# A decoder layer: GpSimd splits half of the query weights, and output weights load into their final place

**Profile.** How to read it: one execution, slowest core, us unless ns; L and a number is a source line. 1 busy time by engine, 2 the same in 40 slices (tenths; PEclk the granted TensorE clock), 3 DMA queues, 4 the chain that set the end, 5 groups by cost and what they waited for, 6 DMA issues and landing times.

```text
span 147.1 us, 2507 instructions; the slowest of 8 cores (144.6 to 147.1 us)
## 1 busy us (share of the span) xinstructions
PE 133.3 (91%) x841; PEld 90.8 (62%) x841; DVE 108.1 (73%) x217; ACT 88.0 (60%) x301; POOL 27.5 (19%) x29
## 2 busy tenths in 40 slices
PE   6489999999999999999999899769999998998950
PEld 2258878863435444454442587569899887896940
DVE  4299995552238757875799999999799866769761
ACT  3396937564857888689295345736549489631201
POOL 8400062300014000000000009523225112200101
PEclk9959999999999999999999999968999999999996
DMA  3899999999999999999625999870000000000002
GB/s 66 239 336 282 346 336 330 339 356 336 260 210 372 312 361 298 373 330 301 218 118 214 276 283 334 259 281 9 0 0 2 0 4 0 2 0 0 4 0 71
DMA packets 8510, 28.90 MB, mean 196 GB/s; under 512 B 1841, under 2 KB 2993, under 8 KB 5810
## 3 DMA queue, kind: packets, MB, share of 16 engines
q1 hardware_dynamic: 8208, 28.56, 59.9%
q10 hardware_dynamic: 290, 0.19, 0.5%
HBM read 28.48 MB, written 0.26 MB: 195 GB/s over the span
## 4 chain that ended last, share of the span: by engine, by line
PE 62%; DVE 15%; issue 9%; DMA 5%; SPq 3%; ACT 2%; POOLq 1%; POOL 0%; DVEq 0%; ACTq 0%
PE ps L898 15%; PE ps L1043 11%; PE ps L1120 8%; PE ps L1174 7%; DMA raw<-in_wqkv 5%; PE ps L940 5%; DVE low L699 4%; PE ps L1029 3%; PE ps L1151 3%; PE ps L914 3%; PE ps L1060 3%; SPq L278 3%; PE ps L1001 2%; DVE low L591 2%; PE ps L1003 2%
## 5 line engine op out<-in xcount | busy, mean ns | idle before, releaser
L330 POOL TENSOR_TENSOR small<-small 128x4 f32<-128x4 f32 (+1 forms) x12 | 16.9, 1409 | 99.0 <-DVE small L776 66.3
L1120 PE MATMUL ps<-high,x1T 128*128 128x512 f32 x64 | 24.1, 421 | 1.1 <-DVE low L699 0.7
L699 DVE TENSOR_TENSOR low<-raw,high 128x2048 fp32r<-128x2048 f32 x8 | 18.3, 2289 | 0.2
L1043 PE MATMUL ps<-raw,vTx 128*64 128x512 f32 x64 | 17.0, 616 | 0.0
L451 ACT ACTIVATE prob<-ps,small 128x256 f32<-128x256 f32 x32 | 14.7, 482 | 1.3 <-DVE small L655 1.3
L914 PE MATMUL ps<-high,xs 128*128 128x512 f32 x40 | 13.6, 405 | 2.0 <-ACT high L378 2.0
L1120 PEld LDWEIGHTS ps<-high,x1T 128*128 128x128 f32 x64 | 12.6, 197 | 3.9 <-issue 1.7
L662 DVE COPY probT<-ps 128x512 f32<-128x512 f32 x8 | 5.5, 690 | 11.8 <-PE ps L898 11.8
L378 ACT ACTIVATE vw<-ps 128x512 fp32r<-128x512 f32 x16 | 9.6, 608 | 6.2 <-PE ps L1043 6.2
L1174 PE MATMUL ps<-vw,xprobT 128*128 128x256 f32 x96 | 13.2, 288 | 0.0
L1120 PE MATMUL ps<-low,x1T 128*128 128x512 f32 x32 | 13.0, 405 | 0.0
(11 more groups left out here) (149 smaller groups left out, 264.1 us busy)
## 6 DMA issues: line engine op xcount, KB each, us to landing
raw<-in_woT SPq DMA_DIRECT2D x8, 1024.0 KB, 13.3
raw<-in_wqT SPq DMA_DIRECT2D x8, 1024.0 KB, 7.3
raw<-in_wqkv SPq DMA_DIRECT2D x12, 256.0 KB, 7.8
raw<-in_wvT SPq DMA_DIRECT2D x2, 1024.0 KB, 11.2
raw<-in_wkT SPq DMA_DIRECT2D x2, 1024.0 KB, 15.9
raw<-in_wout SPq DMA_DIRECT2D x1, 1024.0 KB, 11.3
raw<-in_baseT SPq DMA_DIRECT2D x1, 1024.0 KB, 10.9
xraw<-in_xT SPq DMA_DIRECT2D x2, 256.0 KB, 6.2
```

The costliest lines, as they stand in the source:

```text
L330: return nc.gpsimd.tensor_tensor(dst, src, cols(MHALF, n), ALU.pow)
L699: tt(low[s][:], raw[s][:], high[g % HI_SLOTS][:].bitcast(F32), ALU.subtract).then_inc(wq_lo, 1)
L1043: last = mm(ps[XS * i:XS * (i + 1), vw_bank(p), :], key_of(vTx, g), raw[(WO0 + g) % SLOTS][:, 2 * (p % 2) + i], start=True, stop=True)
L1120: last = mm(ps[:, g % 2, :], x1T[a][:, k], w[:, k], start=first and n == 0, stop=final and n == len(ks) * len(passes) - 1)
```

**Old kernel.**

| | before |
|---|---|
| median of 3 runs (lowest to highest) | 149.53 us (149.24 to 149.62) |
| profiled execution, its time / its span | 149.01 us / 147.1 us |
| busy share of the span: PE, DVE, ACT, POOL | 91%, 73%, 60%, 19% |
| share of the chain that ended last: PE, DVE, issue, DMA | 62%, 15%, 9%, 5% |
| load of a 1 MB query chunk, issue to landing, median | 7.3 us |

**Computes.**

```python
x = layernorm(x + self_attention(x))      # 32 heads of 16, causal, rope
# cross attention to 64 context rows, 32 query heads of 128, 8 key and value heads
q = rmsnorm(x @ q_proj_w.T, q_norm_w)     # q_proj_w: 4096 x 512, 8 chunks of 512 outputs
k = rmsnorm(ctx @ k_proj_w.T, k_norm_w)
v = ctx @ v_proj_w.T
p = softmax(q @ k.T / sqrt(128) + mask)
x = layernorm(x + (p @ v) @ o_proj_w.T)   # o_proj_w: 512 x 4096
x = layernorm(x + base(x) + lora_experts(x))   # 2 of 8 gates
```

**Change tried.** The output weights `woT` get their own 8 KB places, where the products `vw` made from them are written later, instead of passing through the raw slots. The query chunks get ten slots and a wide one, and their loads are spread between those of `woT`: chunks 0 to 3 are loaded during the projections and the attention, chunk 4 after the last attention scores, 5 to 7 after query rounds 0 to 2. GpSimd splits chunks 0 to 3 after it has added the output bias to the residual. VectorE splits chunk 4 at the start and in round 1 of the queries, and 5 to 7 with the subtraction in halves, for which TensorE waits half by half. ScalarE no longer copies chunk 2. The context keys are transposed and copied in attention round 2 (PSUM bank 1) instead of after the attention. The base weights of the last part are loaded once the output product is done. Some small tiles move.

```diff
+CV_SLOTS, CK_SLOTS, OUT_SLOT = (3, 4), (5, 6), 5
+WQ_SLOTS = ((0, 7), (1, 8), (2, 9), (3, 4), (10, 6), (0, 7), (1, 8), (2, 9))
+BASE_SLOTS = (5, 4)
+BY_POOL, EARLY = 4, 5
...
+        wo = [at(f"wo{g}", 80 + 8 * g, [P, KC, 512], F32) for g in range(XG)]
...
+            load_wo(0)
+            sp.wait_ge(qkv_mm, 2)
+            load_wq(0)
+            load_wo(1)
+            sp.wait_ge(s_lo, 4)
+            sp.dma_start(xres[:], x).then_inc(d_late, 16)
...
+            sp.wait_ge(qkv_mm, 3)
+            load_wq(1)
+            sp.wait_ge(rope_done, 3)
+            load_wo(2)
+            sp.wait_ge(qkv_mm, 5)
+            load_wq(2)
+            load_wo(3)
+            sp.wait_ge(cv_mm, 1)
+            load_wq(3)
+            sp.wait_ge(stk_mm, FILLS)
+            for g in (4, 5):
+                load_wo(g)
+            sp.wait_ge(ck_mm, 1)
+            load(OUT_SLOT, wout.rearrange("(k p) n -> p k n", p=P), d_wout)
+            load_wo(6)
+            sp.wait_ge(ck_tr, 1)
+            load_wo(7)
+            sp.wait_ge(s_mm, UNITS)
+            load_wq(4)
             sp.wait_ge(o_mm, 1)
+            load(BASE_SLOTS[0], baseT, d_base)
+            for g in range(EARLY, XG):
+                sp.wait_ge(q_mm, g + 1 - EARLY)
+                load_wq(g)
...
+            def split_queries(g):
+                raw_slot, high_slot = WQ_SLOTS[g]
+                pool.wait_ge(d_wq[g], 16)
+                pool.wait_ge(*((qkv_mm, 2), (qkv_mm, 3), (qkv_mm, 5), (cv_mm, 1))[g])
+                nc.gpsimd.tensor_copy(part[high_slot][:], raw[raw_slot][:]).then_inc(wq_hi, 1)
+                pool.wait_ge(wq_hi, g + 1)
+                minus(part[raw_slot][:], raw[raw_slot][:], part[high_slot][:]).then_inc(wq_lo, 1)
+
             pool.wait_ge(ck_ms, 1)
             root(cols(KR, 4), cols(KMS, 4), 4).then_inc(ck_r, 1)
             pool.wait_ge(d_late, 16 * N_LATE)
             nc.gpsimd.tensor_tensor(xres[:], xres[:], outbs[:], ALU.add).then_inc(o_res, 1)
+            for g in range(BY_POOL):
+                split_queries(g)
...
-            chunk_here(act, WQ0 + WQ_BY_ACT)
-            act.wait_ge(qkv_mm, 5)
-            copy(high[WQ_BY_ACT % HI_SLOTS][:], raw[(WQ0 + WQ_BY_ACT) % SLOTS][:]).then_inc(wq_hi_act, 1)
             att_columns(W8 - 1)
             vw_high(VW_AFTER[1])
-            keys_out()
...
-                if u == UNITS - 2:
-                    wq_high(0)
-                if u == UNITS - 1:
-                    wq_low(0)
             att_rows(W8 - 1)
             vw_low(VW_AFTER[0])
-            wq_high(1)
             vw_low(VW_AFTER[1])
...
-            wq_low(1)
             spread(0, cen1[:])
...
-            wq_low(2)
...
+            wq_high(4)
             for i in range(XG):
...
-                if HI_SLOTS <= i + 2 < XG:
-                    wq_high(i + 2)
-                    wq_low(i + 2)
+                if i == 1:
+                    wq_low(4, 0)
+                    wq_low(4, 1)
+                if i == 2:
+                    wq_high(5)
+                if i == 3:
+                    wq_low(5, 0)
+                if i == 4:
+                    wq_high(6)
+                if i == 5:
+                    wq_low(6, 1)
+                if i == 6:
+                    wq_low(7, 0)
                 if i >= 2:
                     cross_norm(i - 2)
+                if i == 3:
+                    wq_low(5, 1)
+                if i == 4:
+                    wq_low(6, 0)
+                if i == 5:
+                    wq_high(7)
+                if i == 6:
+                    wq_low(7, 1)
...
                 turn_queries(i - 1)
+                if i >= BY_POOL:
+                    pe.wait_ge(wq_lo_dve, 2 * (i - BY_POOL) + 2)
                 query_passes(i, PASSES, (2, 3), False, True)
```

More of the change, by code:

```diff
@@ L41 @@
 assert MASK_A * MASK_B == MASK_VAL
-SLOTS, HI_SLOTS = 7, 3
+SLOTS, WIDE = 10, 184
 OUT_ROUNDS, XT_SLOTS = {3: 0, 4: 1, 5: 2}, 4
-QKV0, CV0, CK0, WO0, OUT0, WQ0, BASE0 = 0, 3, 5, 7, 15, 16, 24
+CV_SLOTS, CK_SLOTS, OUT_SLOT = (3, 4), (5, 6), 5
+WQ_SLOTS = ((0, 7), (1, 8), (2, 9), (3, 4), (10, 6), (0, 7), (1, 8), (2, 9))
+BASE_SLOTS = (5, 4)
+BY_POOL, EARLY = 4, 5
 POOL_CONSTS = 7
@@ L62, in decoder_layer @@
         ps = ctx.enter_context(nc.psum_tensor("ps", [P, 8, 512], F32))
-        raw = [at(f"raw{s}", 8 * s, [P, KC, 512], F32) for s in range(SLOTS)]
-        low = [at(f"low{s}", 8 * s, [P, KC, 512], F32R) for s in range(SLOTS)]
-        high = [at(f"high{s}", 56 + 8 * s, [P, KC, 512], F32R) for s in range(HI_SLOTS)]
+        places = [8 * s for s in range(SLOTS)] + [WIDE]
+        raw = [at(f"raw{s}", kb, [P, KC, 512], F32) for s, kb in enumerate(places)]
+        part = [at(f"part{s}", kb, [P, KC, 512], F32R) for s, kb in enumerate(places)]
+        low, high = part[0:3], part[7:10]
+        wo = [at(f"wo{g}", 80 + 8 * g, [P, KC, 512], F32) for g in range(XG)]
         vw = [[at(f"vw{p}_{a}", 80 + 4 * p + 2 * a, [P, E], F32R) for a in range(2)] for p in range(PAIRS)]
@@ L80, in decoder_layer @@
         rot = at("rot", 162, [P, 3, E], F32)
-        zeros = at("zeros", 92, [P, 512], BF16)
+        zeros = at("zeros", 164, [P, 512], BF16)
         stk = [at(f"stk{t}", 112 + 8 * t, [P, H, STK], F32R) for t in range(3)]
@@ L105, in decoder_layer @@
         att = at("att", 166, [P, E], F32)
-        attT = at("attT", 142, [P, KC, P], F32)
+        attT = at("attT", 162, [P, KC, P], F32)
         x1 = at("x1", 168, [P, E], F32)
@@ L115, in decoder_layer @@
         cen2 = at("cen2", 164, [P, E], F32)
-        sum1 = at("sum1", 190, [P, E], F32)
+        sum1 = at("sum1", 192, [P, E], F32)
         sum2 = at("sum2", 192, [P, E], F32)
@@ L148, in decoder_layer @@
             sem, ("d_x", "d_x2", "d_bias", "d_rope", "d_ident", "d_late", "d_ffn", "d_out"))
-        d_slot = [sem(f"d_slot{s}") for s in range(SLOTS)]
-        d_part = [[sem(f"d_part{n}_{k}") for k in range(KC)] for n in range(CV0)]
+        d_cv, d_ck = ([sem(f"d_{name}{n}") for n in range(2)] for name in ("cv", "ck"))
+        d_wo, d_wq = ([sem(f"d_{name}{g}") for g in range(XG)] for name in ("wo", "wq"))
+        d_wout, d_base = sem("d_wout"), sem("d_base")
+        d_part = [[sem(f"d_part{n}_{k}") for k in range(KC)] for n in range(3)]
         x_hi, x_lo, w_hi, w_lo, dve_consts, pool_consts = map(
@@ L165, in decoder_layer @@
         x1_tr, x1_hi, x1_lo, x1_done = map(sem, ("x1_tr", "x1_hi", "x1_lo", "x1_done"))
-        wq_hi, wq_hi_act, wq_lo, q_mm, qn_sb, q_sq, q_ms, q_r = map(
-            sem, ("wq_hi", "wq_hi_act", "wq_lo", "q_mm", "qn_sb", "q_sq", "q_ms", "q_r"))
+        wq_hi, wq_hi_dve, wq_lo, wq_lo_dve, q_mm, qn_sb, q_sq, q_ms, q_r = map(
+            sem, ("wq_hi", "wq_hi_dve", "wq_lo", "wq_lo_dve", "q_mm", "qn_sb", "q_sq", "q_ms", "q_r"))
         qt_mm, qt_sb, sc_mm, sc_sb, xp_max, xp_exp, xp_rec, xp_norm = map(
@@ L182, in heads @@
             return ap.rearrange("p (a b) -> p a b", a=n)
-        def chunk_here(eng, n):
-            eng.wait_ge(d_slot[n % SLOTS], 16 * (n // SLOTS + (n % SLOTS >= CV0)))
         def part_here(eng, n, k):
@@ L244, in decoder_layer, with wq_low_done @@
         BIAS_PART = (1, 1, 0, 2, 2)
-        WQ_BY_ACT = 2
-        BASE_HI, GATE_BANK = (XG - 1 - 2) % HI_SLOTS, 5
+        KEYS_ROUND, KEYS_BANK = 2, 1
+        GATE_BANK = 5
         X1_BANKS, X2_BANKS, BASE_BANKS, LOW_BANK = (3, 2), (0, 3), (2, 1), 4
[L250 to L253, removed]
+        def wq_low_done(g):
+            return (wq_lo, g + 1) if g < BY_POOL else (wq_lo_dve, 2 * (g - BY_POOL) + 1)
         def cross_bank(g):
@@ L269, in _, with load, load_wo, load_wq @@
         def _(sp):
-            def load(n, src):
-                sp.dma_start(raw[n % SLOTS][:], src).then_inc(d_slot[n % SLOTS], 16)
+            def load(s, src, here):
+                sp.dma_start(raw[s][:], src).then_inc(here, 16)
+            def load_wo(g):
+                sp.dma_start(wo[g][:], woT[g]).then_inc(d_wo[g], 16)
+            def load_wq(g):
+                load(WQ_SLOTS[g][0], wqT[g], d_wq[g])
             def qkv_part(n):
@@ L277, in load_part @@
             def load_part(n, k):
-                sp.dma_start(raw[QKV0 + n][:, k], qkv_part(n)[:, k]).then_inc(d_part[n][k], 16)
+                sp.dma_start(raw[n][:, k], qkv_part(n)[:, k]).then_inc(d_part[n][k], 16)
             sp.dma_start(xraw[:, 0:2], xT[:, 0:2]).then_inc(d_x, 16)
@@ L292, in _ @@
             for n in range(2):
-                load(CV0 + n, wvT[n])
+                load(CV_SLOTS[n], wvT[n], d_cv[n])
             for n in range(2):
[L295 to L310, removed]
+                load(CK_SLOTS[n], wkT[n], d_ck[n])
+            load_wo(0)
[4 more added lines that the diff above has]
+            sp.dma_start(xres[:], x).then_inc(d_late, 16)
+            sp.dma_start(outbs[:], outb.partition_broadcast(P)).then_inc(d_late, 16)
+            sp.wait_ge(qkv_mm, 3)
[17 more added lines that the diff above has]
+            load_wq(4)
             sp.wait_ge(o_mm, 1)
```

(78 more changed lines are left out.)

**Estimate beforehand.** VectorE, not TensorE, was taken to set the pace from output product to fourth query chunk. Gains of 3.4 and 0.9 us made 4.3 us, the transposes' 0.6 us about returned: 145.3 us, 4.2 us less, between 143.6 and 148.3 us.

**Effect.** Faster: a run takes 1.4% less time than it did.

The changed kernel took 147.66 us (147.13 to 148.21, 4 runs) beside 149.57 us (149.24 to 149.90) for the kernel before: ratio 0.986, 95% interval 0.984 to 0.989, 1.9 us faster. The forecast was 145.3 us. Some executions of any kernel fall in a slower state of the chip, and the times and ratios here leave them out: 161.49 us with two loads moved back, 150.80 and 150.86 us of the changed kernel on the second chip, and 163.63 us of the kernel before.

A forecast was written before the change was run, and what follows sets the result against it.

The forecast's parts named there:

- The second step: Attention: the keys' transposes cost 0.6 us, and the freed VectorE gives back about as much at its end.
- a late query chunk (chunk 5): Query rounds: chunk 5, loaded near 83.6 us, lands about 7 us later at 90 to 91 us, just in time.
- VectorE set the pace of the first query rounds: Output product to fourth query chunk: VectorE's 2.29 us subtractions set the pace; about 8 us of its time is freed.
- The size, 4.3 us: Query rounds: probabilities turned near 93.3 us instead of 96.75 us, 3.4 us earlier, plus 0.9 us from six slow matmuls.
- The slow clock: After the wait at 96.75 us: six matmuls take 2.32 us instead of 1.39 us, giving back 0.9 us.
- The keys' transposes: Attention rounds: the transposes, formerly in a gap, cost 0.6 us; freed VectorE returns about as much at the attention's end.
- GpSimd has room: Before the first query root: subtraction 5.2 us, with copy 8 to 9 us a chunk; four chunks end near 80 us.
- The forecast way to a slower end: GpSimd needs over 11 us a chunk, query roots start near 92 us, kernel takes 151 us; slower had chance 0.11.

**Why the gain came at less than half the size.**

Two things were forecast: a gain of 4.3 us in the query rounds, and nothing lost in the attention, where the keys' transposes would cost 0.6 us and a less busy VectorE would give as much back. The gain came. The second step failed: it had no term for output weights that land later, and the attention lost 1.8 of the 4.4 us that the query rounds gained (means of the cores).

- **The main cause: output weights that land late.** The prediction looked for a late query chunk (chunk 5) and never checked the other loads in the same queue. The DMA engines are busy at a share of 0.94 to 1.01 from 20 to 70 us in both kernels, so every query chunk put among the output weights moves those behind it back. At 336 GB/s one chunk of 1.05 MB takes about 3.1 us (an estimate). Output-weight chunk 4 was issued at 36 us in both kernels; with four query chunks ahead of it, it landed at 63.5 us instead of 50.5 us (means of the cores). The `wo` load ending the wait on the slowest core was issued at 37.11 us and landed 27.84 us later; TensorE, which had no gap in the attention before, waited 2.02 us for it. Over the cores the waits were 0 to 3.2 us and the stage took 51.0 to 54.1 us instead of 50.5 us; the kernel ends with its slowest core, so the largest waits count most. With two query loads moved behind output-weight chunks 3 and 5, and nothing else changed, chunk 4 landed at 60.4 us, the waits for these weights shrank to at most 0.6 us a core, and the kernel took 145.8 us beside 149.4 us for the kernel before (ratio 0.975 instead of 0.986). GpSimd's splits ran beside the attention all the same, so they are not the cause. The Trainium skill, in "DMA: Bandwidth & Descriptors", section "Queues, rings and completion order", says that each DMA engine takes its descriptors in ring order, though completions need not come in that order. The trace agrees: from 48 to 77 us the 1 MB loads of the changed kernel landed in the order of their issue, about 3 us apart, and moving two query chunks behind the needed ones brought chunk 3 from 57.0 to 54.0 us and chunk 4 from 63.5 to 60.4 us.
- **VectorE set the pace of the first query rounds: right.** With the splits of chunks 0 to 3 taken from VectorE and ScalarE and the later ones placed anew, the query matmuls went from 40.2 us (mean of the cores) to 35.8 us. With GpSimd splitting only three chunks and VectorE's splits back ahead of the norm, the stage took 37.8 us on all cores and the kernel 2.0 us more than with the loads reordered alone. So VectorE's splits ahead of the norms hold 2.0 of the 4.4 us; the rest, with chunks 0 to 2, was not tried by itself.
- **The size, 4.3 us: right on average, by luck.** It was worked out on one core of the kernel before, the slowest, where the clock had fallen after a wait. The probabilities were to be turned 12.5 us after the rounds begin, 3.4 us earlier than before; they were turned after 12.6 us. The slow clock was put at 0.9 us, for six query matmuls (2.32 us instead of 1.39 us); the six transposes just ahead of them had run slow too (1.54 us, now 0.66 us) and were left out, another 0.9 us. So this core's stage gained 5.2 us. Three of the eight cores had the slow clock (query matmuls 41.0 to 41.1 us, gain 5.2 us), five had not (39.7 us, gain 3.9 us), and the mean, 4.4 us, happens to lie near the forecast.
- **The keys' transposes: cost right, the return wrong.** They were forecast to cost 0.6 us in the attention, with as much given back by the freed VectorE at its end. Doing them twice cost 0.45 us more. Cores without a wait needed 50.8 to 51.0 us for the stage instead of 50.5 us: little or nothing came back.
- **GpSimd has room: right.** Estimated at 8 to 9 us a chunk, it took 6.4 us (a subtraction of 2048 columns 4.54 us, not 5.2 us) and finished at 72.3 us. The forecast way to a slower end, late query roots, did not come up. Nor did a late query chunk 5: it landed 5.7 us after its issue (forecast 7 us), and VectorE waited 0.2 us for it on the slowest core.
- **The other way to a slower end was real and wasn't named.** On a second chip the same kernel took 149.4 us beside 150.15 us, a difference that is not clear of noise. In the profile there (150.17 us) the waits for the output weights were 0.7 to 2.9 us, and on three cores the clock fell after them, which cost another 1.7 to 3.1 us. With output-weight chunks 3 to 6 moved ahead of query chunks, the kernel took 146.68 us on that chip. Why the clock fell on these cores and not on a core that waited 2.0 us in the first profile stays open; in the kernel before, all eight cores waited 2.0 us in the fourth query round, and it fell on three.

The forecast also took the gain from the slowest core of before and let it pass to the end undiminished. The slowest core of the changed kernel is another one, with the second largest wait (2.0 us). Beside the slowest core before, it begins the attention 0.8 us later, loses 2.5 us in it, gains 5.2 us in the query matmuls and loses 0.2 us in the rest, 1.7 us in all. What set the later start was not tried.

**What to carry to other kernels.**

When a load is moved earlier in a queue that is already full, list every load behind it and compare its new landing time with its first use; the megabytes moved ahead, divided by the rate in the windows view, are the delay. Free time on an engine is not enough to move work there: its operands have to come in earlier too, and that is paid where the transfers are already the tightest. Compare the stage on all cores rather than on the slowest alone: here the attention less its waits agrees within 0.1 us over the eight cores of the first profile, and this separates the terms that one core mixes.

**What the runs showed of the hardware.**

- A gap of about 2 us in a full TensorE stage can cost more than itself: 1.82 us of waiting on one core was followed by about 7 us of work at a lower clock, in which four matmuls took up to 1.98 us instead of 1.08 us; on other cores gaps of 1.5 and 2.0 us had no such effect. The kernel before shows it with equal gaps: all eight cores waited 2.0 us at the same point, and the granted clock fell there on cores 4, 6 and 7 alone (0.83 to 0.84 from 90 to 100 us, 1.00 on the others), whose query matmuls took 41.0 to 41.1 us instead of 39.7 us. Core 0, then core 7, of that kernel:

```profile
96.64 0.44 PE L898 MATMUL ps<-identf,xprob 128*128 128x128 f32 x2 [1.98 <-DVE xprob L796]
```

```profile
96.75 0.68 PE L898 MATMUL ps<-identf,xprob 128*128 128x128 f32 x2 [2.00 <-DVE xprob L796]
```

- GpSimd beside VectorE. In the attention GpSimd's casts and subtractions slowed nothing that mattered: VectorE's 128x512 operations of `vw` took 682 ns before and after, with one operand in PSUM. In the kernel with output-weight chunk 6 first, the last split ran later, into the first layer norm. On core 3 (start, us, engine) its subtraction and VectorE's two centring operations overlap:

```profile
77.70 4.54 POOL L348 TENSOR_TENSOR part<-raw,part 128x2048 fp32r<-128x2048 f32 x1
```

```profile
81.20 1.44 DVE L748 TENSOR_SCALAR cen<-sum,small 128x256 f32<-128x256 f32 x2
```

  GpSimd ends at 82.24 us, VectorE's pair at 82.64 us. On core 0 of the same run, where GpSimd ended at 81.69 us, the pair began at 81.95 us and took 0.62 us:

```profile
81.95 0.62 DVE L748 TENSOR_SCALAR cen<-sum,small 128x256 f32<-128x256 f32 x2
```

  On cores 1, 3, 4 and 5 it took 1.35, 1.44, 0.83 and 1.19 us and ended 0.4 us after GpSimd did. Cores 1 and 5, which waited for no load, took 51.4 us for the attention instead of 50.9 us. The Trainium skill, in "SBUF — State Buffer", section "SBUF: two separate sides", describes a port pair that VectorE in a 2-port mode and GpSimd lock for a whole instruction, the other being blocked until it ends. The trace agrees: on all four cores where VectorE's pair began while GpSimd's subtraction ran, the pair's end follows GpSimd's end by 0.4 us, and not its own start.
